# Graph network on one core: weighed sums of the attention passes in three PSUM banks instead of two, with a batch's weights copied out of PSUM

### What does this kernel compute?

```python
def _gat_conv(x, src, dst, W, att_src, att_dst, bias, heads, out_c):
    n = x.shape[0]
    h = (x @ W).reshape(n, heads, out_c)
    a_src = jnp.einsum('nhc,hc->nh', h, att_src)
    a_dst = jnp.einsum('nhc,hc->nh', h, att_dst)
    e = jax.nn.leaky_relu(a_src[src] + a_dst[dst], NEG_SLOPE)
    m = jax.ops.segment_max(e, dst, num_segments=n)
    p = jnp.exp(e - m[dst])
    denom = jax.ops.segment_sum(p, dst, num_segments=n)
    alpha = p / (denom[dst] + 1e-16)
    msg = h[src] * alpha[:, :, None]
    out = jax.ops.segment_sum(msg, dst, num_segments=n)
    return out.reshape(n, heads * out_c) + bias
```

### What does the change do?

The weighed sums of a group's two halves take banks 3, 4 and 5 in turn, so that TensorE waits for the additions of three halves earlier and not of two. Bank 3 comes free because a batch's turned weights always go into bank 2, from where VectorE copies them into SBUF (words 2560 to 2816 of `xT`) before it weighs the batch's first group; all eight weighings then read the copy. The semaphore `att_built` is dropped, and its waiter takes `terms_built` at 2.

```diff
+        kept_weights = xT[:, 2560:2816]
...
-        att_built, terms_built, mean_ready, flags_ready = (
-            sem("att_built"), sem("terms_built"), sem("mean_ready"), sem("flags_ready"))
+        terms_built, mean_ready, flags_ready = sem("terms_built"), sem("mean_ready"), sem("flags_ready")
+        weights_kept = sem("weights_kept")
...
-        def gat_bank(j, width):
+        def gat_bank(g, j, width):
 
-            return ps[:, 4 + j // 2, (j % 2) * 256:(j % 2) * 256 + width]
+            return ps[:, 3 + (2 * g + j // 2) % 3, (j % 2) * 256:(j % 2) * 256 + width]
...
-            pe.wait_ge(att_built, 1)
+            pe.wait_ge(terms_built, 2)
...
                     pe.wait_ge(weights_ready, batch_at + x + 1)
-                    if x >= 2:
-                        pe.wait_ge(weighed, at + (x - 1) * BATCH)
+                    if x:
+                        pe.wait_ge(weights_kept, batch_at + x)
                     for i in range(2):
-                        mm = pe.transpose(ps[:, 2 + x % 2, i * R:(i + 1) * R], weights_T[0:R, i, :], ident[0:R, 0:R])
+                        mm = pe.transpose(ps[:, 2, i * R:(i + 1) * R], weights_T[0:R, i, :], ident[0:R, 0:R])
                     mm.then_inc(weights_turned, 1)
...
                         pe.wait_ge(onehot_ready, base[k] + g + 1)
-                    if g:
-                        pe.wait_ge(accumulated, sums_before(k) + G * (g - 1) + 2 * pair + 2)
+                    if 2 * g + pair >= 3:
+                        pe.wait_ge(accumulated, sums_before(k) + 2 * (2 * g + pair - 3) + 2)
                     for j in (2 * pair, 2 * pair + 1):
-                        mm = pe.matmul(gat_bank(j, width), onehot_of(k, g)[:, j, :],
+                        mm = pe.matmul(gat_bank(g, j, width), onehot_of(k, g)[:, j, :],
                                        weighted[:, g % 2, j, 0:width], start=True, stop=True)
...
-            dve.sem_inc(att_built, 1)
...
                         dve.wait_ge(weights_turned, batch_at + x + 1)
+                        dve.wait_ge(weighed, n * NG + g)
+                        dve.tensor_copy(kept_weights[:, 0:2 * R], ps[:, 2, 0:2 * R]).then_inc(weights_kept, 1)
+                        dve.wait_ge(weights_kept, batch_at + x + 1)
...
-                    both = ps[:, 2 + x % 2, 0:2 * R]
+                    both = kept_weights[:, 0:2 * R]
...
-                    accumulate(k, g, tiles, lambda j: gat_bank(j, width).unsqueeze(1),
+                    accumulate(k, g, tiles, lambda j: gat_bank(g, j, width).unsqueeze(1),
                                lambda t: acc[:, bass.ds(t, 1), :])
```

### Where does the old version spend its time?

One profiled execution on the slowest core, in us unless ns is written; L12 is line 12 of the kernel. 1 busy time (PEld: TensorE's weight loads), 2 busy tenths in 40 slices (PEclk: granted clock), 3 DMA queues, 4 the chain that ended last, 5 costly groups with the idle time before them and its releaser, 6 DMA issues.

```text
span 3343.9 us, 48124 instructions
## 1 busy us (share of the span) xinstructions
PE 2435.4 (73%) x11311; PEld 1945.3 (58%) x11311; DVE 2224.2 (67%) x5084; ACT 1651.9 (49%) x3627; POOL 1591.8 (48%) x1656
## 2 busy tenths in 40 slices
PE   6777777846767676447767765999988966666675
PEld 4665665525555555335555554888877865555563
DVE  5888888456666666636666667444778676666668
ACT  2887887615555555345555553442222444444443
POOL 4777772067777650177777730000000017777770
PEclk8999999965555555555555556999999988888887
DMA  6555552035544441244444424675778754444440
GB/s 207 156 160 155 160 161 85 4 86 112 113 106 111 106 105 45 60 105 110 106 107 108 111 51 143 233 242 188 240 249 262 252 193 145 151 151 149 152 142 21
DMA packets 390935, 463.38 MB, mean 139 GB/s; under 512 B 168359, under 2 KB 290366, under 8 KB 385712
## 3 DMA queue, kind: packets, MB, share of 16 engines
q1 hardware_dynamic: 324758, 262.57, 26.8%
q0 software_dynamic: 63088, 192.63, 21.1%
q10 hardware_dynamic: 2828, 5.18, 0.5%
HBM read 383.76 MB, written 76.37 MB: 138 GB/s over the span
## 4 chain that ended last, share of the span: by engine, by line
PE 44%; DVE 21%; POOL 14%; issue 11%; ACT 3%; DMA 3%; DVEq 2%; ACTq 1%; SPq 0%; POOLq 0%
POOL y_and_h L745 12%; PE ps L1000 12%; PE ps L1067 11%; PE ps L877 6%; PE ps L1016 5%; DVE y_and_h L1693 3%; DVE big L1665 3%; PE ps L964 3%; DVE ps L1685 2%; DVE ps L2175 2%; DVE ea_sb L2181 2%; POOL big L731 2%; DMA maxima_blocks<-ea_sb 2%; ACT w_sb L1424 2%; PE ps L813 1%
## 5 line engine op out<-in xcount | busy, mean ns | idle before, releaser
L731 POOL DMA_INDIRECT big<-table_gat,src_idx x832 | 805.6, 968 | 629.1 <-DMA table_gat<-y_and_h 309.8
L1665 DVE TENSOR_TENSOR big<-big,ps 128x257 f32 (+3 forms) x1664 | 593.1, 356 | 297.7 <-PE ps L1000 69.1
L1424 ACT ACTIVATE w_sb<-ps 128x200 uint16 x784 | 261.7, 334 | 567.8 <-PE ps L1016 560.2
L745 POOL DMA_INDIRECT y_and_h<-table_pool,src_block x391 | 394.8, 1010 | 169.9 <-issue 118.9
L716 POOL DMA_INDIRECT big<-table_mlp,src_block x391 | 371.5, 950 | 157.6 <-issue 116.7
L1471 ACT ACTIVATE big<-big 128x3432 f32<-128x3432 uint16 (+1 forms) x72 | 210.1, 2919 | 367.6 <-PE ps L1067 367.6
L760 POOL DMA_DIRECT2D big<-adj x36 | 19.2, 532 | 712.9 <-ACT big L1471 643.9
L877 PE MATMUL ps<-w_sb,ea_sb 128*128 128x256 f32 x832 | 210.7, 397 | 128.8 <-DVE y_and_h L1693 117.3
L1067 PE MATMUL ps<-big,y_and_h 128*128 128x264 f32 (+1 forms) x1200 | 276.3, 392 | 22.9 <-DVE w_run L2218 22.8
L1223 PE MATMUL ps<-big,y_and_h 128*128 x624 | 195.7, 468 | 132.4 <-DVE big L2283 130.7
L1000 PE MATMUL ps<-y_and_h,rows 128*128 128x136 f32 (+1 forms) x672 | 191.9, 444 | 112.1 <-DVE big L1665 111.7
(11 more groups left out here) (350 smaller groups left out, 5340.0 us busy)
## 6 DMA issues: line engine op xcount, KB each, us to landing
big<-adj POOLq DMA_DIRECT2D x33, 1650.0 KB, 8.6
rows<-in_ea_swept SPq DMA_DIRECT2D x194, 256.0 KB, 3.5
adj<-w_sb SPq DMA_DIRECT2D x784, 50.0 KB
ea_sb<-in_ea_blocks SPq DMA_DIRECT2D x416, 64.0 KB
ea_sb<-rel_rows SPq DMA_DIRECT2D x208, 128.0 KB
maxima_blocks<-ea_sb SPq DMA_DIRECT2D x97, 256.0 KB, 2.6
rows<-in_ea_rows SPq DMA_DIRECT2D x97, 256.0 KB, 2.6
s_run<-border_flat SPq DMA_DIRECT2D x146, 128.2 KB, 5.9
```

The costliest lines, as they stand in the source:

```text
L731: pool.indirect_dma_start(ring[:, step % GAT_RING, :], None, table[k], bass.IndirectOffsetOnAxis(src_idx[:, step:step + 1], 0))\
L745: pool.indirect_dma_start(pool_rows[q][:, i, :], None, table["pool"], bass.IndirectOffsetOnAxis(src_block[:, block:block + 1], 0)).then_in ...
L1424: act.activation(staging[:, (4 * quad + j) % STAGED, :], ps[:, 6:8, :][:, bass.ds(halves_of[j + 1], 1), 0:CW].rearrange("p o n -> p (o n)" ...
L1665: dve.tensor_tensor(to, to, bank_of(j), ALU.add).then_inc(accumulated, 1)
```

### How fast was the old version?

| what | value |
| --- | --- |
| time, median of 3 runs | 3344.82 us (3343.13 to 3345.17) |
| the profiled execution: its own time | 3345.75 us |
| its span in the profile | 3343.9 us |
| mean granted TensorE clock of the span | 0.754 |
| busy: TensorE matmul, VectorE, ScalarE, GpSimd | 73%, 67%, 49%, 48% |
| first and last start of the weighed sums, L1000 | 757.3 us, 2023.7 us |

### What happened to the run time?

New time over old: 0.985, so faster.

| kernel | median us | ratio to before, 95% interval |
| --- | --- | --- |
| before | 3344.99 (3343.13 to 3348.69) | |
| changed | 3295.07 (3294.49 to 3302.72) | 0.985 (0.9837 to 0.9863) |

The change makes the kernel 49.9 us faster; 3285 us (3250 to 3325) were predicted. Lines 1000, 2002, 2004 and 731 of before are now 1001, 2005, 2007 and 732. The span of the profiled execution is 3300.9 us, 43.0 us shorter than before; it is the slowest of the four (3302.7 us, the others 3294.5 to 3295.3 us), so stretches of this trace add up to 43 us and not to 49.9 us.

What follows compares the result with a forecast made beforehand. The prediction took the coupled TensorE, VectorE and ScalarE loop to bound the attention passes, with GpSimd's gathers the next limit. From 91 us of waits, 8 us copy cost and about 70 us room it took 60: 3344.8 - 60 = 3285 us, range 3250 to 3325.

Steps and rivals of the forecast that it cites:

- The sum of the waits: Three TensorE waits at each batch head, in both attention passes, each give up to 1.27 us: 91 us for 24 batches.
- VectorE's own wait before its scan: VectorE idles 2.70 us for TensorE before its scan, so time won on TensorE comes back to it.
- That the gathers would cut it: GpSimd's gathers in the attention passes, 75 steps in 100 us against 80 back to back, become the limit after some 6%.
- The cost of the copy: One VectorE copy per batch, estimated 0.3 us and mostly in idle time: 8 us at most over 26 batches.
- The other side: TensorE-ScalarE adjacency counts hold the loop, early halves only move idle time, copy adds 8 us: 3353 us; slower, chance 0.07.
- a limit of 70 us: The two attention passes of 416 steps can shrink by about 70 us before GpSimd's gathers are the limit.

### Why was the prediction right on the gain and where a step of it failed?

**The main cause.** The third bank lets TensorE start the first half of a group's weighed sums without waiting for the additions of the group before. It is worth 90.5 us where the gathers leave room: with one gather in four left out of both kernels, the two took 3327.3 and 3236.8 us. With all gathers in place, 49.9 us are left (3345.0 to 3295.1 us), so the gathers take 40.6 us of it. The copy alone, with two banks, left the time as it was (3345.2 us, ratio 1.0001, 0.999 to 1.0013); the third bank alone, with the weights read from PSUM, gave 3279.7 us (0.9808, 0.9782 to 0.9833).

**The sum of the waits: right, with one term missing.** The prediction took three waits of TensorE at each batch head, where VectorE has its work of once per batch ahead of the additions (the scaling of the sums, the logits, the scans that find the running maxima), each shortened by the distance from the first half of a group to the second, 1.27 us, and counted 91 us for 24 batches. The two kernels with fewer gathers lie 90.5 us apart. The traces show it at its places: in the nine middle batches of pass 1 the mean waits of TensorE at the scaling, the logits and the scans go from 1.89, 2.06 and 4.35 us to 0.65, 0.80 and 3.18 us between these two, 1.2 to 1.3 us less each. VectorE's own wait before its scan, with all gathers, went from 2.70 to 1.11 us, as was said: what TensorE wins comes back to it. But one term was missing. Behind the last scan of pass 2, where only the last scaling is left of the batch heads, the kernel before waited 1.0 us at each of the last seven groups, and with the third bank 0.1 to 0.8 us; this stretch went from 39.3 to 30.2 us, with and without the fewer gathers alike within 0.1 us (the mean granted clock of its last eight groups also rose, from 0.50 to 0.67, so not all of the 9.1 us need be the bank's). That 91 met 90.5 so closely is in part luck.

**That the gathers would cut it: right in kind, for a wrong reason.** The prediction read 75 gathers in 100 us against 80 back to back, and took the difference for room in the passes, 6% or about 70 us. There was no such room. The 80 came from 0.95 us a gather and 0.30 us to the next, but the wait that it had read between two was 132.4 / 363 = 0.36 us; with that it is 76 in 100 us, the rate at which the gathers ran. The difference of about 0.06 us is a gap of 2.3 to 4.2 us once in 32 gathers, which the 0.30 us left out. In the kernel before, the 416 gathers of a pass already ran without a stop for the ring but for 15.6 us in both passes: 0.944 us each in the median, 0.305 us between two, and the gap, which is 43 us a batch. The batches took 47.4 us, and the gathers simply ended earlier.

The room was this lead, counted to the last piece of work that needs the rows, the scan of the last batch. In pass 1 the last gather of the kernel before ended 65.0 us ahead of that scan, in pass 2 only 19.5 us. The third bank alone won 43.5 us up to the end of pass 1 (1358.7 to 1315.2 us). In pass 2 the lead went down to 5.1 us and no further, in the changed kernel as in the one with the third bank alone: the time from the first gather of the pass to its last scan is then the gathers' own, 573.4 and 563.7 us, and 5.1 us. That time went from 580.6 us only to 578.5 and 568.8 us. With one gather in four left out it was 517.6 us. The changed kernel did nine batches of pass 2 in 399.8 us instead of 420.0 us, and then waited 10.2 and 15.9 us for rows in the last two, which took 82.4 us instead of 64.9 us.

**The cost of the copy: mis-placed.** The prediction counted one copy a batch, an estimated 0.3 us, 8 us at most, for which it named no row. The copy took 0.424 us in pass 1 and 0.224 us in pass 2, but what it changed was the operand of the eight weighings behind it. In pass 1 these read four words that lie 32 apart: 0.681 us from PSUM, 1.045 us from SBUF, and 0.686 us from SBUF when the four lie side by side. The Trainium skill, "SBUF — State Buffer", section "Door 1: The DMA port swizzle", says that each access that crosses to a new 16-byte line of SBUF pays a penalty; the trace agrees, since four neighbouring fp32 words cost nothing extra and four words 32 apart cost 0.36 us over 512 elements.

VectorE had time for this. GpSimd had not: in pass 1 the gathers over 1.05 us went from 35 to 99, their stretch from 563.9 to 592.2 us, and VectorE began to wait for rows in pass 1 too (11.8 us in six waits). That the slow gathers and not the slow weighing carry the cost is shown by the changed kernel with one gather in four left out: the weighing still took 1.043 us, but pass 1 was 519.4 us from first scan to last and not 531.3 us; with all gathers and the weights read from PSUM it was 516.7 us. Counted from the traces, of the gathers that began while a weighing ran none was over 1.05 us in either pass while the weights came from PSUM (44 and 44 gathers), and 64 of 80 and 21 of 44 were with the weights in SBUF; with the four words side by side it was 27 of 44 and 26 of 48, and the longest of them took 1.42 us instead of 1.93 us. The Trainium skill, "SBUF — State Buffer", section "Who interferes with whom", says that a VectorE instruction with two SBUF inputs contends with a GpSimd instruction that reads SBUF; the trace agrees for these gathers. The whole of it is 15.4 us, the distance to the kernel with the third bank and without the copy; the other 25 us that the gathers take are what is left of the 40.6 us, their plain rate.

**The other side.** That the chain of adjacency counts between TensorE and ScalarE holds the loop, so that an early first half only moves idle time, was the way to 3353 us. It does not: the batches went from 47.3 to 43.8 us in pass 1 where the gathers left room. The forecast of 60 us was a cut of 91 us by judgement, with a limit of 70 us beside it that rested on the wrong room; 49.9 us was measured. The range held, and that 60 lay near 50 is luck as far as the gathers go.

### What carries over to other kernels?

When a loop of engines waits at a batch head, a further PSUM bank was worth the distance between the two pieces of work that it uncouples, once per wait, as long as nothing else set the pace; that could be read from one timeline. Before counting it in full, compare the rate of whatever feeds the loop in its own stretch, first gather to last and long gaps included, with the loop's period. A feeder that ends early has its lead as room, counted to the last piece of work that needs it (here 65.0 us in one pass and 19.5 us in the other), and not its gaps. And when a value is moved from PSUM to SBUF, look at the instructions that read it, at the distance of their words and at whether both of their operands now lie in SBUF beside a busy GpSimd.

### What did the runs show of the hardware?

- A VectorE multiply of 128x512 fp32 whose second operand steps over four words 32 apart takes 0.681 us from PSUM and 1.045 us from SBUF; with the words side by side in SBUF 0.686 us.
- An indirect gather of 128 rows takes GpSimd 0.944 us and 0.305 us to the next. Where it began while VectorE ran the multiply with both operands in SBUF it often took longer, up to 1.93 us beside the one of 1.045 us and up to 1.46 us beside the one of 0.69 us; beside the multiply with one operand in PSUM it took at most 0.96 us.
- In every kernel with all its gathers, GpSimd had a gap of 2.3 to 4.7 us once in 32 gathers, also where it waited for nothing. At 26 gaps it is a share of the gathers' rate; what it is was not tried.
